# A decoder layer on one core: extra TensorE products, read by nobody, in waits of the first two and last two steps

### What is the reference?

```python
x = layernorm(x + attn(x, w_qkv, w_out))            # 16 heads of 16, causal window of 128 keys + first 16 keys
x = layernorm(x + xattn(x, ctx, ctx, wq, wk, wv))   # one head of 256, causal, with biases
x = layernorm(x + ffn(x, ...))                      # nested widths 256, 128, 64, 32 for four quarters of the
                                                    # tokens, layernorm inside, 8 heads of 32, no mask
```

### What was edited?

VectorE fills a bf16 tile of 128x512 with ones as its first instruction. A new function, `keep_busy(n, bank)`, issues n TensorE products of 128 by 512 columns from that tile into a PSUM bank that holds nothing needed at that point. It is called 8 times over ahead of step 0; 12, 4, 5 and 3 in step 1; 4, 3 and 10 in step 17; and 4, 5, 2, 3 and 10 in step 18: 73 products. Two calls have a wait ahead of them that keeps the bank's last reader safe, one in step 1 waits for the copy of V, and that ahead of step 0 for the tile of ones. The other steps are unchanged.

```diff
@@ -110,6 +110,7 @@
 
         mask_last = CST[:, CONST_COLS["band"][0]:CONST_COLS["causal"][1]]
         ones32 = sb("ones32", [P, 32])
+        idle_work = sb("idle_work", [P, 512], BF16)
         minus_half = sb("minus_half", [P, 4])
 
 
@@ -173,7 +174,7 @@
         xT_in, x_in, ctxT_in = sem("xT_in"), sem("x_in"), sem("ctxT_in")
         q_out1, k_out1, stacks1_in = (sem(n) for n in ("q_out1", "k_out1", "stacks1_in"))
         out_stored = sem("out_stored")
-        const_ready, pool_ready = sem("const_ready"), sem("pool_ready")
+        const_ready, pool_ready, idle_ready = sem("const_ready"), sem("pool_ready"), sem("idle_ready")
 
         proj1, scores1, mrows1, scoresT1, pv1, attn1 = (
             sem(n) for n in ("proj1", "scores1", "mrows1", "scoresT1", "pv1", "attn1"))
@@ -569,6 +570,7 @@
 
         @block.vector
         def _(dve):
+            nc.vector.memset(idle_work[:], 1.0).then_inc(idle_ready, 1)
             dve.wait_ge(consts_in, 16)
             cst = lambda n, lo=0, hi=P: CST[lo:hi, CONST_COLS[n][0]:CONST_COLS[n][1]]
             def prepare_constants():
@@ -879,6 +881,12 @@
                         last = mm(bank[:, u * S:u * S + S], q1[0:MROW, h, P:S], k1[0:MROW, h, :],
                                   start=True, stop=True)
                 last.then_inc(scores1, 1)
+
+            def keep_busy(n, bank):
+
+
+                for _ in range(n):
+                    mm(BANKS[bank], idle_work[:, 0:P], idle_work[:], start=True, stop=True)
 
             def C2_first(t):
 
@@ -1114,7 +1122,9 @@
                     if on("P", t) and early(t) == first:
                         P_v(t, i)
 
+                last_one, second_last = fixed(t) and t == NB + LAG["C"] - 1, fixed(t) and t == NB + LAG["C"] - 2
                 if early(t):
+                    keep_busy(12, "c1")
                     for projection in (Pq, Pk, Pv):
                         for i in range(4):
                             projection(i, first=True)
@@ -1161,24 +1171,40 @@
                     S2(t)
                 Pk(0)
                 Pk(1)
+                if last_one:
+                    pe.wait_ge(v3_plain, NB)
+                    keep_busy(4, "m1")
                 if on("C", t):
                     C2_last(t)
                 Pk(2)
                 Pk(3)
+                if second_last:
+                    pe.wait_ge(v2_ready, NB)
+                    keep_busy(4, "m1")
                 if on("B", t):
                     turn_P2(t)
+                if early(t):
+                    keep_busy(4, "c1")
                 if on("A", t):
                     turn_max(t, "A", "mT1", msplit1, nmaxp1, mrows1)
                 Pv(0)
+                if last_one:
+                    keep_busy(5, "m1")
                 if on("C", t):
                     turn_max3(t)
                 if on("B", t):
                     Y2_product(t)
+                if last_one:
+                    keep_busy(2, "m1")
                 if on("C", t):
                     C3_scores(t, 0)
                 Pv(1)
                 Pv(2)
                 Pv(3)
+                if last_one or second_last:
+                    keep_busy(3, "m1")
+                if early(t):
+                    keep_busy(5, "c1")
                 if on("C", t):
                     C3_scores(t, 1)
                     C3_products(t, 0)
@@ -1196,6 +1222,8 @@
                 scores(2, 1)
                 products(0)
                 scores(2, 2)
+                if last_one or second_last:
+                    keep_busy(10, "m1")
                 if on("C", t):
                     C4(t)
                 scores(3, 0)
@@ -1210,10 +1238,16 @@
                     C1_qk(t, "C1k", W3k)
                 if on("A", t):
                     A4(t, 0)
+                if early(t):
+                    pe.wait_ge(v1_ready, 2)
+                    keep_busy(3, "m1")
+                if on("A", t):
                     A4(t, 1)
                 if on("C1", t):
                     C1_v(t)
 
+            pe.wait_ge(idle_ready, 1)
+            keep_busy(8, "c1")
             pe.wait_ge(w1_in, 16)
             steps(pe, run)
```

### What does the profiler show before the change?

The page is one execution under the profiler, slowest core; times in us unless marked ns, Lnnn a source line. Parts: engine busy times, 40 slices in busy tenths (PEclk is TensorE's granted clock), DMA queues, the critical chain, the costliest instruction groups (busy, mean ns, idle before and its releaser), DMA issues.

```text
span 729.3 us, 17950 instructions
## 1 busy us (share of the span) xinstructions
PE 665.3 (91%) x6176; PEld 492.2 (67%) x6192; DVE 486.3 (67%) x1802; ACT 349.8 (48%) x753; POOL 252.8 (35%) x444
## 2 busy tenths in 40 slices
PE   4788999999999999999999999999999999979764
PEld 3456677777767777677767777767777776657443
DVE  3656486867767686767767686668777686754442
ACT  2134546364634546373644646463654646354321
POOL 3132434352433434343333425243343425224010
PEclk9689999999999999999999999999999999999775
DMA  8935243251606143251605234151605233100000
GB/s 245 252 117 152 66 130 89 88 145 45 188 17 179 51 119 97 80 152 44 187 16 164 67 100 116 66 165 38 193 17 168 65 102 103 44 2 15 2 15 14
DMA packets 46893, 71.38 MB, mean 98 GB/s; under 512 B 3760, under 2 KB 39280, under 8 KB 43760
## 3 DMA queue, kind: packets, MB, share of 16 engines
q1 hardware_dynamic: 46832, 70.67, 32.6%
HBM read 41.30 MB, written 29.36 MB: 97 GB/s over the span
## 4 chain that ended last, share of the span: by engine, by line
PE 77%; DVE 13%; issue 6%; ACT 2%; DMA 1%; POOL 1%; DVEq 0%; SPq 0%; ACTq 0%; POOLq 0%
PE misc L812 10%; PE acc L812 8%; PE misc L818 7%; PE acc L1012 6%; DVE rsum L707 4%; PE misc L1088 4%; PE acc L1065 4%; PE row_ps L879 3%; PE row_ps L812 3%; PE col_ps L985 3%; PE col_ps L1037 3%; PE row_ps L895 2%; DVE XN L780 2%; PE misc L944 2%; PE row_ps L874 2%
## 5 line engine op out<-in xcount | busy, mean ns | idle before, releaser
L674 DVE CUSTOM_DVE_ANT_0 unused<-row_ps,CST 128x256 f32<-128x256 f32 x256 | 92.5, 419 | 7.1 <-issue 6.7
L408 POOL TENSOR_TENSOR parts<-rest,parts 128x512 bf16<-128x512 f32 x32 | 42.3, 1322 | 158.1 <-ACT parts L462 158.1
L415 POOL TENSOR_TENSOR rstd<-vare,minus_half 128x2 f32<-128x2 f32 (+1 forms) x48 | 38.9, 810 | 149.0 <-DVE nmean L601 96.6
L812 PE MATMUL acc<-XT,W 128*128 128x256 f32 x256 | 72.9, 406 | 10.3 <-DMA XT<-in_xT 10.3
L547 ACT ACTIVATE PT<-col_ps 128x512 f32<-128x512 f32 x128 | 69.4, 594 | 26.9 <-PE col_ps L1039 26.1
L400 POOL TENSOR_SCALAR_AFFINE_SELECT PT<-PT 128x512 f32<-128x512 f32 x128 | 82.0, 641 | 0.0
L707 DVE RECIPROCAL rsum<-acc 128x128 f32<-128x128 f32 (+1 forms) x64 | 36.9, 615 | 60.7 <-PE acc L1012 60.7
L812 PEld LDWEIGHTS acc<-XT,W 128*128 128x128 f32 x256 | 48.4, 203 | 21.1 <-issue 10.3
L664 DVE TENSOR_REDUCE nmax<-row_ps 128x4 f32<-128x512 f32 x64 | 43.2, 677 | 20.6 <-PE row_ps L874 10.3
L395 POOL TENSOR_TENSOR pool_fence<-minus_half 128x1 f32<-128x1 f32 x128 | 24.9, 195 | 81.1 <-ACT PT L547 81.0
L1037 PE MATMUL col_ps<-Q,K 128*128 128x256 bf16 x256 | 48.8, 283 | 3.6 <-DVE Q L659 1.6
(11 more groups left out here) (147 smaller groups left out, 1718.3 us busy)
## 6 DMA issues: line engine op xcount, KB each, us to landing
stacks_dram<-parts SPq DMA_DIRECT2D x32, 384.0 KB, 4.2
Q<-stacks_dram SPq DMA_DIRECT2D x16, 768.0 KB, 5.4
K<-stacks_dram SPq DMA_DIRECT2D x16, 768.0 KB, 5.5
stacks_dram<-parts SPq DMA_DIRECT2D x32, 256.0 KB, 3.5
XT<-in_xT SPq DMA_DIRECT2D x16, 256.0 KB, 3.2
stacks_dram<-parts SPq DMA_DIRECT2D x32, 128.0 KB, 2.6
XR<-in_x SPq DMA_DIRECT2D x16, 256.0 KB, 2.8
CT<-in_ctxT SPq DMA_DIRECT2D x16, 256.0 KB, 3.2
```

What stands on the lines that cost most here:

```text
L408: nc.gpsimd.tensor_tensor(parts[:, i, 2, :, :].rearrange("p m t -> p (m t)"), rest[:, i, :], parts[:, i, 1, :, :].rearrange("p m t -> p (m ...
L674: last = nc.vector.tensor_tensor_reduce(unused[:, h, :], row_ps[:, j % 2, u * S:u * S + S], mask_last[:], -1.0, 3.0e38, ALU.add, ALU.min, ...
L812: return mm(bank_of(fill)[:, m * S:m * S + n], w[:, k, m * P:m * P + P], xt[:, k, 0:n], start=(k == 0), stop=(k == 1), skip_group_check=True)
```

### How fast was the old version?

| what | value |
|---|---|
| time, median of 3 | 728.18 us (725.29 to 729.07) |
| profiled execution, own time | 730.98 us |
| its span | 729.3 us |
| TensorE busy (PE) | 665.3 us, 91% |
| mean granted TensorE clock | 0.961 |
| VectorE, ScalarE, GpSimd busy | 67%, 48%, 35% |
| chain that ended last | PE 77%, DVE 13%, issue 6%, ACT 2% |
| first slices of PE busy, 18.2 us each, in tenths | 4, 7, 8, 8, then 9 |
| last slices of PE busy | 9, 7, 9, 7, 6, 4 |
| TensorE wait ahead of C4 in step 17 | 4.08 us |
| TensorE wait ahead of C4 in step 18 | 3.21 us |
| TensorE wait for XT in step 1 | 4.30 us |

### Faster or slower?

Run time went down by 1.2%.

The median of the changed kernel is 721.75 us (717.58 to 726.05, 22 runs) beside 731.38 us (725.29 to 737.71, 22 runs, the first three of them those of the median given above) of the kernel before. The ratio is 0.9883, with a 95% interval of 0.9863 to 0.9903: faster by 1.2%, or 8.6 us of 731.38.

The account below looks back on a forecast made before the run. TensorE was taken to set the end almost alone, 77% of the chain of waits. The tail's 7.9 us less 2 gave 5.9; with 2 at the start, 7.9 us saved: 720.3 us, range 714.5 to 725.5.

Parts of the forecast that it names:

- five stretches at or near 0.50: Last two steps: TensorE busy 4.00, 2.82, 2.82, 2.37 and 4.67 us at low clock; 6.0 plus 1.9 us to gain.
- overruns and to stretches that still run slow: Last two steps: 2 us taken off the 7.9; at half rate products ahead of the last projection overrun by up to 1 us.
- the start would give 2 us: Step 2's sixteen projection products take 6.53 us, 3.46 at the later rate; 3.1 us to be had, 2 counted.
- the stacks that pass through memory: At the start: scores behind the projections also wait for these, DMA engines near full; 2 us counted of 3.1.
- ScalarE's softmax: At the start, behind the stacks: said to pace the scores, so nothing more was counted.
- The way to a slower end: Clock stays 1.2 GHz through added work: 0.44 us apiece, ten overruns of about 0.5 us, 733 us; slower: chance 0.05.

### Why was the prediction right in its total and wrong in its split?

The forecast was 720.3 us, 7.9 us under the 728.18 us known then; the kernel took 721.75 us, by the ratio 8.6 us under the 731.38 us that the kernel before took in all its runs. The main cause is the one forecast: TensorE is on the critical path in the last two steps, it ran there at 1.2 GHz because it had waited for VectorE and ScalarE before, and products that nobody reads, run in those waits, keep it at 2.4 GHz. In the two profiled executions the same pieces of work on the chain took 5.38 us less in step 17 and 4.39 us less in step 18, 9.8 us together, and everything ahead of step 17 took 0.24 us more. With the same 73 products at 8 columns instead of 512 the gain was gone (ratio 1.0002, 0.9970 to 1.0034) and the clock was at 0.50 again; with the products of the last two steps alone it was all there (0.9870, 0.9825 to 0.9915).

Point by point:

- That the last two steps (the tail) had about 7.9 us to give, from five stretches at or near 0.50: the mechanism was right and the size short by 1.9 us. The five stretches left out work at a lowered clock between them, above all the output projection and the query projection of step 17, 4.30 us together and 2.63 us after the change; the granted clock was 0.77 and 0.66 in the windows of 3 us around them, which the sum did not count.
- That 2 us of it would be lost to overruns and to stretches that still run slow: wrong in the profiled execution, where nearly no added product of the tail is on the chain and no stretch stayed slow. The ten products ahead of each output projection (C4) take 2.3 us in waits of 4.1 and 3.2 us. (At half rate 4.4 us would overrun the shorter wait by 1.2 us, not by the 1 us that was given.) It is not always so: with the tail's products alone one execution still lost the clock in the wait ahead of the output projection of step 17, and its step 17 took 32.64 us instead of 30.84.
- That the start would give 2 us, from sixteen projections at the full rate: this is the step that failed. The projections did run at the full rate (3.72 us for 6.53), and nothing came of it: with the products at the start alone the ratio was 1.0007 (0.9979 to 1.0036). The prediction named the stacks that pass through memory but let them cost only a third of the gain, and took ScalarE's softmax for the pace behind them, where in step 1 VectorE's maxima come first. The K stacks were sent for 1.3 us earlier (17.38 us beside 18.67), TensorE stood 3.35 us for them, and its clock fell at the end of that wait. Behind them VectorE's maxima took 8.8 and 9.0 us where TensorE's first scores ran at the full rate (with the wait filled, and in the kernel before) and 9.5 us here, where they ran at half. The nine added products behind the scores then ran at half rate, and the second scores started 0.5 us later than before. With that wait filled by fifteen more products, step 2 began 0.5 us earlier than in the changed kernel, in one execution of each.
- The way to a slower end, added products at half rate that overrun the waits, did happen at the start, where it set the second scores back by 0.5 us, and not in the tail; the forecast for it was 5 us.

So the total was nearly right because two errors offset each other: 3.9 us too little from the tail in the profiled pair, 2 us too much from the start, and a difference of 9.6 us in that pair of which 8.6 us stand in the medians' ratio.

What stays open: a start worth up to about 1.5 us is inside the interval of the run with the start's products alone. The profiled executions do not rule it out either: step 2 began at 50.11, 49.88 and 49.61 us in the three with full-length products at the start, and at 50.04, 50.27 and 51.24 us in the three without. One execution of each kernel was profiled, and the steps between 2 and 17, the same code in all of them, took from 614.4 to 617.8 us, so a difference of a microsecond is told by pieces of the chain and not by spans.

### What carries over to other kernels?

In this kernel, where TensorE was on the critical path at a granted clock of 0.50, close to half of its busy time there was to be had (second half of the third block's scores: 1.80 us, then 1.00), and filling the waits ahead with full-length products got it. To size such a gain elsewhere, add up every piece on the chain at half rate, not only the long windows. Count each such stretch only where the chain leaves TensorE for nothing slower: ahead of a wait for a DMA, or of a run of VectorE work, a faster clock moves the wait and ends there. Size the filling to the wait at the full rate, and look at whether the clock is up when it starts, since at half rate the same products take twice as long (here five in 2.31 us, where at the full rate ten took 2.32 us) and are themselves in the way.

### What did the runs show of the hardware?

- Products of 8 columns, ten of them in 0.40 us, left the clock at 0.50 in the last two steps; of 512 columns, ten in 2.32 us in the same place, left it at 1.00 in five of the six waits ahead of the output projection (C4) in three profiled executions, and let it fall in the sixth. The Trainium skill, "TensorE: Matmul & The Clock Gate", section "What's actually happening", puts the state down to how busy the array has been recently, and these executions agree.
- When the clock comes back differs between executions of the same work. Step 17 without added products of full length took 36.27, 34.44 and 38.97 us in three profiled executions, and step 18 took 23.77, 23.66 and 24.04 us. With them step 17 took 30.84, 32.64 and 31.19 us, and step 18 took 19.37 us in all three.
- At the very start the granted clock reads 1.00 while products take twice as long as later: in the kernel before the window from 4 to 10 us reads 1.00, and its eight projection products of 256 columns take 3.71 us on the chain, 464 ns each, where later ones take 215 ns.
